# A recommender's last tile: top layers on two halves of 64 samples, with the samples as weights

## What was changed

In the last tile alone the two top layers are computed in two halves of 64 samples, which are the groups 0 and 1, and 2 and 3, of the products. For this `feats` and `dots` hold the samples in their own order. The relay of the first half is issued when groups 0 and 1 are copied, that of the second at the end, two of its four chunks from ScalarE's queue. In `late0` and `late1` 32 samples are the stationary operand, and the weights move, as four column blocks whose outputs lie on 32 partitions each. The results have samples on the partitions; VectorE turns them in blocks of 32x32 (`transpose`), which puts hidden units on the partitions again, and applies the leaky function. The biases and `num_part`, turned the same way early on, are put into PSUM by a matmul with the identity (`late_start`). The plan of the last tile's steps moves the second top layer of the tile before from behind the dots to steps 12 and 13, projects the last-but-one step ahead of the last transpose, and has other throwaway matmuls.

```diff
         return {0: (("dots", u, 1),), 1: (("dots", u, 2),), 2: (("dots", u, 3),),
-                5: (("top0", u, 0),), 6: (("top0", u, 1),), 7: (("top0", u, 2),), 8: (("top0", u, 3),),
-                14: (("dots", t, 0),), 15: (("dots", t, 1),)}
+                6: (("top0", u, 0),), 7: (("top0", u, 1),), 8: (("top0", u, 2),), 9: (("top0", u, 3),),
+                12: (("top1", u, 0),), 13: (("top1", u, 1),), 14: (("dots", t, 0),), 15: (("dots", t, 1),)}
...
-    KEEP_BUSY = {0: 256, 1: 256, 2: 256, 3: 448, 4: 448, 5: 128, 6: 128, 7: 128, 9: 224, 10: 224, 11: 224, 12: 224, 13: 224, 16: 224, 17: 224}
+    KEEP_BUSY = {0: 256, 1: 256, 2: 256, 3: 448, 4: 448, 5: 448, 6: 128, 7: 128, 10: 96}
+    BY_ACT = (1, 3)
+    LATE = P // 2
+    BLOCK = 32
+    def late(u):
+        return slice(LATE * u, LATE * u + LATE)
...
                         sp.dma_start(inter[part:part + ns * ms, c, :], dots[n:n + ns, m:m + ms, :]).then_inc(relaid[c], 16)
-        def by_sample(t):
-            return feats[t % 2][:].rearrange("p (q g) n -> p g q n", g=QUAD)
-            q0 = QUADS * g + GROUP * group
-            return dots[:, :, q0:q0 + GROUP], src.rearrange("n (q m) -> n m q", q=GROUP)
+            s0 = QUAD * GROUP * group + GROUP * g
+            return dots[:, :, s0:s0 + GROUP], src.rearrange("n (q m) -> n m q", q=GROUP)
+        def wait_late_dots(engine, u):
+            engine.wait_ge(dots_by_dve, 2 * (GROUPS * (TILES - 1) + GROUPS // 2 * (u + 1)))
+            engine.wait_ge(dots_by_act, 2 * (GROUPS * (TILES - 1) + GROUPS // 2 * (u + 1)))
+            engine.wait_ge(hidden_done, BOT + TOP * (TILES - 2) + 2)
+        def relay_late(queue, u, c):
+            for part, n, ns, m, ms in CHUNKS[c]:
+                queue.dma_start(inter[part:part + ns * ms, c, late(u)], dots[n:n + ns, m:m + ms, late(u)]
+                                ).then_inc(relaid[c] if u == 0 else relaid_second[c], 16)
...
-            sp.wait_ge(score_placed, TILES)
+            for u in range(2):
+                wait_late_dots(sp, u)
+                for c in range(len(CHUNKS)):
+                    if u == 0 or c not in BY_ACT:
+                        relay_late(nc.sync, u, c)
+            sp.wait_ge(score_placed, TILES + 1)
             sp.dma_start(out.rearrange("(o b) -> o b", o=1), score[:]).then_inc(stored, 16)
...
                     dve.wait_ge(dots_done, GROUPS * (t - 1))
-                qs = slice(0, QUADS) if half is None else slice(QUADS // 2 * half, QUADS // 2 * (half + 1))
-                count = qs.stop - qs.start
+                samples = slice(0, P) if half is None else late(half)
+                count = samples.stop - samples.start
                 nc.vector.tensor_tensor(
-                    by_sample(t)[:, :, qs, 2 * j + 1:2 * j + 3],
-                    ps_p[:, :, 0:QUAD * count].rearrange("p f (g q) -> p g q f", g=QUAD),
-                    cols[:, 2 * j:2 * j + 2].unsqueeze(1).unsqueeze(1).broadcast_to([P, QUAD, count, 2]),
+                    feats[t % 2][:, samples, 2 * j + 1:2 * j + 3],
+                    ps_p[:, :, 0:count].rearrange("p f s -> p s f"),
+                    cols[:, 2 * j:2 * j + 2].unsqueeze(1).broadcast_to([P, count, 2]),
                     ALU.add).then_inc(feats_placed, 1)
...
+            def late_constants():
+                dve.wait_ge(hidden_read, BOT)
+                for b in range(TOP0):
+                    nc.vector.transpose(num_late[:, b, :], num_part[:, b, P * (TILES - 1):P * TILES]).then_inc(late_ready, 1)
+                nc.vector.tensor_copy(bias_wide[:], cols[:, COLUMNS["top1"]].unsqueeze(2).broadcast_to([P, TOP1, LATE])
+                                      ).then_inc(bias_widened, 1)
+                dve.wait_ge(bias_widened, 1)
+                for b in range(TOP1):
+                    nc.vector.transpose(bias_late[:, b, :], bias_wide[:, b, :]).then_inc(late_ready, 1)
+            def late0(u):
+                dve.wait_ge(late0_done, u + 1)
+                nc.vector.transpose(pre0_late[:, u, :, :].rearrange("p b s -> p (b s)"), ps_h[1 - u][:, 0:TOP0 * LATE]
+                                    ).then_inc(late0_read, 1)
+                dve.wait_ge(late0_read, u + 1)
+                for k in range(2):
+                    block = slice(BLOCK * k, BLOCK * k + BLOCK)
+                    leaky(ht0_late[:, u, :, block], pre0_late[:, u, :, block]).then_inc(late0_placed, 1)
+            def late1(u):
+                dve.wait_ge(late1_done, u + 1)
+                nc.vector.transpose(pre1_late[:, u, :, :].rearrange("p b s -> p (b s)"), ps_p[:, u, 0:TOP1 * LATE]
+                                    ).then_inc(late1_read, 1)
+                dve.wait_ge(late1_read, u + 1)
+                leaky(ht1_late[:, u, :, :], pre1_late[:, u, :, :]).then_inc(late1_placed, 1)
             for h in range(H0 // P):
...
                 place_dots(TILES - 1, group)
-            for h in range(TOP1):
-                top1(TILES - 2, h)
-            top0(TILES - 1)
-            for h in range(TOP1):
-                top1(TILES - 1, h)
+            for u in range(2):
+                late0(u)
+            for u in range(2):
+                late1(u)
...
                 for q in range(GROUP):
-                    pos = QUAD * (GROUP * group + q)
                     for g in range(QUAD):
-                        one = buf[:, pos + g, :]
+                        one = buf[:, QUAD * GROUP * group + GROUP * g + q, :]
                         last = nc.tensor.matmul(
...
                 last.then_inc(logit_done, 1)
+            def late_start(u):
+                pe.wait_ge(late_ready, TOP0 + TOP1)
+                pe.wait_ge(hidden_read, read_by_act(BOT + TOP * (TILES - 2) + 2 + u))
+                nc.tensor.matmul(ps_h[1 - u][:, 0:TOP0 * LATE], ident[:], num_late[:, :, late(u)], start=True, stop=False)
+                pe.wait_ge(feats_placed, len(STEPS))
+                nc.tensor.matmul(ps_p[:, u, 0:TOP1 * LATE], ident[:], bias_late[:].rearrange("p b s -> p (b s)"),
+                                 start=True, stop=False)
+            def late0(u):
+                for chunk in range(len(CHUNKS)):
+                    count = ROWS[chunk]
+                    if u == 0:
+                        pe.wait_ge(relaid[chunk], 16 * len(CHUNKS[chunk]) * TILES)
+                    else:
+                        pe.wait_ge(relaid_second[chunk], 16 * len(CHUNKS[chunk]))
+                    columns = wt0[0:count, chunk, :].rearrange("k (b j r) -> k j b r", j=QUAD, r=BLOCK)
+                    for k in range(2):
+                        for j in range(QUAD):
+                            into = ps_h[1 - u][BLOCK * j:BLOCK * j + BLOCK, 0:TOP0 * LATE]
+                            at = LATE * u + BLOCK * k
+                            last = nc.tensor.matmul(
+                                into.rearrange("s (b k r) -> s k b r", b=TOP0, k=2)[:, k],
+                                inter[0:count, chunk, at:at + BLOCK], columns[:, j],
+                                start=False, stop=(chunk == len(CHUNKS) - 1 and k == 1))
+                last.then_inc(late0_done, 1)
+            def late1(u):
+                for k in range(2):
+                    pe.wait_ge(late0_placed, 2 * u + k + 1)
+                    for b in range(TOP0):
+                        columns = wt1[:, b, :].rearrange("k (b j r) -> k j b r", j=QUAD, r=BLOCK)
+                        for j in range(QUAD):
+                            into = ps_p[BLOCK * j:BLOCK * j + BLOCK, u, 0:TOP1 * LATE]
+                            last = nc.tensor.matmul(
+                                into.rearrange("s (b k r) -> s k b r", b=TOP1, k=2)[:, k],
+                                ht0_late[:, u, b, BLOCK * k:BLOCK * k + BLOCK], columns[:, j],
+                                start=False, stop=(b == TOP0 - 1 and k == 1))
+                last.then_inc(late1_done, 1)
+            def late_logit(u):
+                pe.wait_ge(score_placed, TILES - 1 + u)
+                pe.wait_ge(late1_placed, u + 1)
+                for b in range(TOP1):
+                    at = COLUMNS["last"].start + b
+                    last = nc.tensor.matmul(ps_t[0:1, late(u)], cols[:, at:at + 1], ht1_late[:, u, b, :],
+                                            start=(b == 0), stop=(b == TOP1 - 1))
+                last.then_inc(late_logit_done, 1)
...
                     keep_busy_at(k - PAIRS * t)
+            spare = ps_g[(GROUPS * (TILES - 1) + OWN) % BANKS]
+            project_pair(len(STEPS) - 2)
+            transpose_pair(len(STEPS) - 1)
+            keep_busy(spare, 2 * P)
+            project_pair(len(STEPS) - 1)
+            keep_busy(spare, 3 * P // 2)
             for group in range(OWN, GROUPS):
                 dot_group(TILES - 1, group)
-            for h in range(TOP1):
-                top1(TILES - 2, h)
-            pe.wait_ge(dots_by_dve, 2 * (GROUPS * (TILES - 1) + 2))
-            pe.wait_ge(dots_by_act, 2 * (GROUPS * (TILES - 1) + 2))
```

(60 more changed lines are left out.)

## The program it belongs to

```python
x = num                                             # [512, 256]
for w, b in bot:                                    # 256 -> 512 -> 256 -> 128
    x = leaky(x @ w + b)                            # leaky: slope 0.01
emb = tables[f, cat[:, f]]                          # 26 tables of 25000 x 64
sp = einsum('fbe,fep->fbp', emb, proj_w) + proj_b   # 64 -> 128 for each feature
feats = concatenate([x[None], sp]).transpose(1, 0, 2)   # [512, 27, 128]
dots = einsum('bne,bme->bnm', feats, feats)
inter = dots[:, triu]                               # 351 pairs
out = concatenate([inter, num], axis=1)             # [512, 607]
for w, b in top[:-1]:                               # 607 -> 512 -> 256
    out = leaky(out @ w + b)
out = sigmoid(out @ w_last + b_last)                # 256 -> 1
```

## Baseline

| | before |
|---|---|
| median of 3 runs | 156.73 us (156.28 to 157.73) |
| the profiled execution, its span | 156.48 us, 154.7 us |
| PE busy | 123.8 us (80%) |
| POOL busy (104 gathers and little else) | 100.8 us (65%) |
| DVE, ACT busy | 57.6 us, 40.6 us |
| mean granted TensorE clock | 0.901 |
| relay `inter<-dots`, from issue to landing | 2.5 us median |
| throwaway matmuls in the last tile (L689) | 32 instructions, 108.6 to 144.2 us |

### Profiler output for the unedited kernel

How to read it: one execution, slowest core, us unless ns; L and a number is a source line. 1 busy time by engine, 2 the same in 40 slices (tenths; PEclk the granted TensorE clock), 3 DMA queues, 4 the chain that set the end, 5 groups by cost and what they waited for, 6 DMA issues and landing times.

```text
span 154.7 us, 3996 instructions
## 1 busy us (share of the span) xinstructions
PE 123.8 (80%) x1610; PEld 83.2 (54%) x1610; DVE 57.6 (37%) x139; ACT 40.6 (26%) x127; POOL 100.8 (65%) x112
## 2 busy tenths in 40 slices
PE   0569799759986864997569669997796899989983
PEld 0434344325444643786356448775553675759871
DVE  1182462432223671135144412164451235453131
ACT  3003312232242540102324210113531013453112
POOL 4777777777777777777777777777777777500000
PEclk9999999999999998579955555799999999995999
DMA  4998756444563246333243353232245411200400
GB/s 117 260 195 185 166 71 77 55 48 51 47 159 28 33 37 85 27 30 25 26 31 27 31 90 26 26 30 24 32 30 88 30 32 23 31 5 4 68 0 1
DMA packets 11241, 9.10 MB, mean 59 GB/s; under 512 B 3262, under 2 KB 8679, under 8 KB 11223
## 3 DMA queue, kind: packets, MB, share of 16 engines
q0 software_dynamic: 3360, 3.45, 25.5%
q1 hardware_dynamic: 7063, 4.35, 13.5%
q10 hardware_dynamic: 800, 1.05, 2.0%
HBM read 7.85 MB, written 0.00 MB: 51 GB/s over the span
## 4 chain that ended last, share of the span: by engine, by line
PE 34%; POOL 33%; issue 13%; DMA 11%; DVE 3%; ACT 2%; SPq 1%; POOLq 1%; ACTq 0%
POOL emb L349 27%; PE ps_h L630 17%; DMA emb<-in_L_rec_tables_dram,index 6%; POOL emb_split L358 6%; PE ps_p L615 5%; PE ps_h L683 3%; PE ps_t L605 3%; PE ps_g L649 3%; DMA rows<-in_L_rec_top_w_dram 3%; DMA emb_split<-in_L_rec_tables_dram,index_split 2%; PE ps_h L670 2%; SPq L288 1%; PE ps_g L689 1%; ACT bot_pre L372 1%; POOLq L160 1%
## 5 line engine op out<-in xcount | busy, mean ns | idle before, releaser
L349 POOL DMA_INDIRECT emb<-in_L_rec_tables_dram,index x94 | 89.3, 950 | 29.2 <-issue 25.9
L513 DVE TENSOR_TENSOR feats<-ps_p,cols 128x256 f32<-128x256 f32 (+1 forms) x57 | 26.8, 470 | 55.1 <-PE ps_p L615 53.3
L615 PE MATMUL ps_p<-embT,wp 64*128 64x128 f32 (+1 forms) x228 | 30.6, 348 | 3.3 <-DVE feats L513 3.3
L615 PEld LDWEIGHTS ps_p<-embT,wp 64*128 64x128 f32 x228 | 19.4, 206 | 16.3 <-issue 10.2
L605 PE MATMUL ps_t<-ident,emb 128*128 128x128 f32 x47 | 15.7, 334 | 15.0 <-DMA emb<-in_L_rec_tables_dram,index 10.8
L391 ACT COPY embT<-ps_t 128x128 f32<-128x128 f32 x47 | 12.5, 265 | 43.3 <-PE ps_t L605 43.0
L670 PE MATMUL ps_h<-inter,wt 128*128 128x128 f32 (+1 forms) x128 | 21.3, 323 | 0.0
L670 PEld LDWEIGHTS ps_h<-inter,wt 128*128 128x128 f32 (+1 forms) x128 | 18.7, 225 | 2.5 <-issue 1.1
L605 PEld LDWEIGHTS ps_t<-ident,emb 128*128 128x128 f32 x47 | 7.2, 153 | 23.6 <-DMA emb<-in_L_rec_tables_dram,index 15.5
L649 PE MATMUL ps_g<-feats 128*32 128x27 f32 x1024 | 14.7, 207 | 1.5 <-issue 1.5
L526 DVE COPY dots<-ps_g 32x216 f32<-32x216 f32 x32 | 11.9, 372 | 9.5 <-PE ps_g L649 8.7
(11 more groups left out here) (41 smaller groups left out, 64.1 us busy)
## 6 DMA issues: line engine op xcount, KB each, us to landing
emb<-in_L_rec_tables_dram,index POOLq DMA_INDIRECT x94, 3.4
wp<-in_L_rec_proj_w_dram SPq DMA_DIRECT2D x2, 416.0 KB, 7.2
num<-in_r_num_dram ACTq DMA_DIRECT2D x1, 512.0 KB, 4.2
wb<-in_L_rec_bot_w_dram ACTq DMA_DIRECT2D x1, 512.0 KB, 5.1
wb<-in_L_rec_bot_w_dram SPq DMA_DIRECT2D x1, 512.0 KB, 9.0
wt0n<-in_L_rec_top_w_dram SPq DMA_DIRECT2D x1, 512.0 KB, 4.5
wt<-in_L_rec_top_w_dram SPq DMA_DIRECT2D x1, 512.0 KB, 4.4
inter<-dots SPq DMA_DIRECT2D x8, 64.0 KB, 2.5
```

Source lines behind the costliest of these rows:

```text
L349: nc.gpsimd.indirect_dma_start(emb[:, f, :], None, table_rows, bass.IndirectOffsetOnAxis(ap=index[:, t, f:f + 1].bitcast(u32), axis=0),).t ...
L513: nc.vector.tensor_tensor(by_sample(t)[:, :, qs, 2 * j + 1:2 * j + 3], ps_p[:, :, 0:QUAD * count].rearrange("p f (g q) -> p g q f", g=QUAD ...
L615: last = nc.tensor.matmul(ps_p[:, f, 0:count], wp[part, j, :], embT[part, k % 2, 0:count], start=True, stop=True)
```

## Expected

GpSimd's gathers were taken to bound the kernel, leaving only the 16 us chain behind the last one. Savings of 0.5, 1.4 and 1.9 us sum to 3.8, less 0.3 for half clock: 153.2 us, range 151.6 to 155.2.

## Measured

Change in run time: +1.6%.

The change takes 159.66 us (median of 4 runs, 158.85 to 160.01) against 156.82 us for the kernel before on the same chip (156.28 to 157.73): a ratio of 1.016, 95% interval 1.0109 to 1.0212. It is slower, where 153.2 us had been forecast. The profiled execution of the change took 158.85 us, its span is 157.0 us.

What follows compares the result with a forecast made beforehand.

Steps and rivals of the forecast that it cites:

- GpSimd sets the end: Up to the last gather: gathers run without pause, the last lands at 137.08 us, and nothing in the diff speeds that up.
- The last-but-one projection ahead of the last transpose: Behind the last gather: the last projection no longer waits behind its 0.39 us and 0.37 us eviction; saves 0.5 us.
- Half of the relays and of the first top layer done earlier: Last tile's first top layer: only the second half remains behind the last copy, ending near 146.2; saves 1.4 us.
- The price of the matmuls: First top layer: overlapping 32-row outputs, some 45 ns per 128 columns at full width, 1.7 to 2.2 us of PE per half.
- The last layers on half the samples: From first top layer to sigmoid: transposes, leaky, matmul, logit and sigmoid on half the samples take 3.0 us; saves 1.9 us.
- The strongest way to slower: Whole tail: fewer throwaway matmuls keep the clock at 0.5, both halves queue on PE, about 158.4 us; slower overall given 0.07.

## Review

### Why the prediction was wrong

The main cause: the change's plan of the last steps makes TensorE late for the last gather. In the change the last transpose starts 5.80 us after GpSimd issues the last gather, before it was 3.72, a loss of 2.08 us. That plan alone, put on the old tail, made the kernel slower by a ratio of 1.0222 (159.98 us against 156.87), with nearly the same 5.81 us; with the plan of before under the new tail it was 3.97 us. The second half of the miss: the new tail, from the start of the last product groups to the end of the sigmoid, takes 13.61 us where the old one took 13.73, so that almost nothing came back. The new tail on the plan of before was slower than the kernel before as well, by a ratio of 1.0092 (1.0052 to 1.0133), so the plan is not the whole of it.

- GpSimd sets the end, so only the 16 us behind the last gather were forecast: this step failed. It holds only while TensorE keeps up, and ahead of the last gather it had nothing to spare: in the stretch from 132 to 136 us before, PE was busy for 4.00 of 4.00 us (line below; the columns are busy us of PE, PEld, DVE, ACT and POOL, the granted clock, the DMA share and GB/s). About 1 us of that was throwaway work, which the change removed, but it put two layer pieces of 1.16 us there, and moved the first layer a step later. Its transposes around these pieces come 1.90 and 1.57 us apart, while GpSimd issues a gather every 1.25 us. So a transpose starts 4.31 us behind the issue of its gather ahead of the two pieces and 5.29 us behind them, where before the same steps went from 4.21 to 3.57. With the same pieces at steps where TensorE waited for gathers, and two throwaway matmuls fewer, the ratio fell from 1.016 to 1.0076; in the profiles half of the 1.5 us gained behind the last issue is an earlier last transpose.

```profile
132.00:136.00 4.00, 4.00 (x148) 2.93 (x146) 2.01 (x7) 1.90 (x8) 1.89 (x2) 1.00 0.21 29
```

- The last-but-one projection ahead of the last transpose was to save 0.5 us. From the last transpose to the last products it did, 0.48 us. But that projection waits for VectorE, which is copying products: TensorE idled 0.69 us before it, now ahead of the transpose. From the last-but-one to the last transpose, the delay behind the gather grows from 5.33 to 5.80 us, where before it grew from 3.62 to 3.72, so most of the saving is lost again in front. With the pieces at earlier steps this wait was still there (4.56 to 5.04 us). The order of the projections was not tried by itself.
- Half of the relays and of the first top layer done earlier was to save 1.4 us. It saved 0.48. The price of the matmuls was right: 32-row outputs overlap, with 127 instructions of 128 columns in 3.88 us, 30.6 ns each, against 120 ns for the full-width form (32 in 3.84 us), a factor of 3.9. The Trainium skill, page TensorEngine Tiling (Array Packing), section Tiling Modes, has four such tiles side by side; the trace agrees to within a tenth. What was missed is what stands around them: the first half started only at 145.94 us, behind the logit of the tile before, four matmuls that put the biases and `num_part` into PSUM, and 0.9 us in which the weight loads stood still for nothing that the profile shows; and the last relay took 4.1 us to land, not 2.5. With the layer pieces at earlier steps that idle time was gone, and this stretch took 4.92 us instead of 5.62 (6.10 before): 1.2 us saved of the 1.4.
- The last layers on half the samples were to be 1.9 us shorter. They became 0.51 longer, for two reasons. The logit of the first half stood in TensorE's program ahead of the second layer of the second half, and held it up for about 1.0 us: TensorE was done with the first half at 150.83 us and went on with the second at 151.84, whose input was there at about 150.7. And TensorE paused 0.65 us near the end with its input there. With the logits last this pause grew to 1.61 us and the time hardly fell; with the earlier steps, the logits last and eight throwaway matmul instructions fewer, it was gone, this stretch took 3.51 us (3.0 had been forecast), and the kernel ran at 0.9955 of the kernel before (0.9915 to 0.9995). So even there the term saved 1.4 us and not 1.9. What was mis-sized in it is the matmuls: 0.5 us had been put for them, and in that kernel the 64 of the second half took 1.15 us, 1.0 of it behind the leaky function; the two transposes took 0.45 and 0.33 us where 0.4 and 0.3 had been put.
- The strongest way to slower was given as a clock at 0.5 through the tail. In the profiled execution it did not happen: from 142 to 150 us the granted clock was 1.00, with fewer throwaway matmuls, and the last products took 1.49 us instead of 1.88. The kernel became slower another way.

What stays open: GpSimd's last issue came 0.88 us later in the change's profile. The delay arises long ahead of the last tile's steps: the 14th gather is issued at 21.86 us against 20.75 before, behind three gathers of 1.25 to 1.42 us where most take 0.94. In the seven profiles of changed kernels the last issue lies between 133.32 and 134.29 us, and the new tail on the old plan had the earliest, so the new layout of the samples does not bring it by itself; whether the rest is chance was not tried. Nor was it tried why the last relay of the second half, from ScalarE's queue, lands after 3.4 to 4.1 us in five of the six profiles with the new tail (2.3 us in the other, with the plan of before); in the fastest variant, with the earlier steps, the logits last and fewer throwaway matmuls, that is what ends last.

### What to carry to other kernels

Work moved ahead of a wait is free only if the engine that does it has idle time there: compare its spacing per step (here 1.57 to 1.90 us) with that of what feeds it (1.25 us), and put it at steps where it waits. When a dependent tail is split in two, look at the order of both halves on every engine, since a short operation of the first half that waits, such as a logit, holds up the second. Count also what the split adds, bias matmuls and twice the DMA issues, before halving the durations.

### What was not expected of the hardware

TensorE's pause near the end sits at a fixed place in its program, not at a dependency that the profile shows. Counted in recorded weight loads (one for each matmul instruction), it stands ahead of the last 10 in the change and also with the logits last, ahead of the last 6 in the two variants with the earlier steps, whose programs have two throwaway matmuls (four instructions) fewer, and nowhere behind the products when eight instructions more were removed. It cost 0.55 to 1.61 us where the program was dense in short matmuls. This points to the supply of instructions, but does not show it: the trace has instruction transfers on a queue of their own, and does not say which instruction waits for which. One, of the change, in the view of the DMA queues from 150 to 152.5 us (queue, kind, packets, MB, share of 16 engines), falls between 150 and 151 us, ahead of the pause that starts at 152.87; none is recorded during the pause itself:

```profile
q8 instruction: 1, 0.02, 3.3%
```

The Trainium skill, page Runtime: NRT & Kernel Launch, section Instruction fetch mechanics, says that instructions come in blocks of 256 and that the cost of a boundary is mostly hidden. This trace fits the first: between the pause at the second bias matmul and that near the end, the change has 255 matmul instructions and about as many weight loads, close to two blocks by an estimate from that page's 256. If the pauses are such boundaries, which is not shown, the second does not hold here, as up to 1.61 us were in plain sight.

Fewer throwaway matmuls did not bring the clock down in the profiled executions: in the stretch behind the last gather it was 1.00 in the change, and 0.51 from 139.4 to 141.2 us before. Ahead of its fall, from 136 to 139.4 us, PE was busy for 2.72 of 3.4 us; in the change, from 136 to 140 us, for 3.31 of 4.0 us, and it did not fall.
